# A graph-attention visit whose turn is rotated: scores first, sums last

### Which function is being tuned?

```
msg = xl[src] + xr[dst]
e   = sum_d leaky_relu(msg) * att              # per edge and head
m   = segment_max(e, dst)
p   = exp(e - m[dst])
out = segment_sum(p * xl[src], dst) / segment_sum(p, dst)
```

### Which lines change?

TensorE's order in a visit becomes: scores of `at`, exponents of `before`, then four pairs of score rows of `at`, with a half of the next visit's (`after`) destinations or sources behind each, the linear part of `after`, the sums of `before`. A row matmul contracts over the 32 partitions of its own group in place of 128. The source matmuls get `is_transpose=True`. The exponents move to the second pair's PSUM bank, so that pair waits for VectorE to have read them (`z_ready`). ScalarE's and VectorE's orders follow; a mask half is now two heads of all edges, and the one-hots are made a visit earlier, with four buffers for `oh_d`.

```diff
-            def act_both(at, before, after):
-                act_relu(at.v, 0)
-                act_factor(before.v)
-                act_relu(at.v, 1)
-                act_weights(before.v)
-                act_scores(at.v)
+            def act_both(at, before, after, then):
+                act_scores(at.par, at.v)
+                act_factor(before.par, before.v)
+                act_weights(before.v)
+                act_rows(at.v)
+                if after is not None:
+                    act_relu(after.v, 0)
+                    act_relu(after.v, 1)
...
             def dve_mask_rows(v):
-                for b in range(2):
-                    dve.wait_ge(bc_copied, 8 * v + HEADS * (b + 1))
-                    rows = score_r[:, b, :].rearrange("p (h n) -> p h n", h=HEADS)
-                    dve.tensor_tensor(rows, rows, mask[:, b * HT * P:(b + 1) * HT * P].rearrange("p (h n) -> p h n", h=1)
-                                      .broadcast_to((P, HEADS, HT * P)), ALU.add)
+                for i in range(2):
+                    dve.wait_ge(bc_copied, 8 * v + HEADS * (i + 1))
+                    rows = score_r.rearrange("p b (h n) -> p b h n", h=HEADS)[:, :, 2 * i:2 * i + 2, :]
+                    dve.tensor_tensor(rows, rows, mask.rearrange("p (b h n) -> p b h n", b=2, h=1)
+                                      .broadcast_to((P, 2, 2, HT * P)), ALU.add)
...
-            def dve_both(at, before, after):
-                if before.w is None:
-                    before.load_window(dve)
-                dve_mask_rows(before.v)
-                dve_maxima(before)
+            def dve_both(at, before, after, then):
+                for x in (before, at):
+                    if x.w is None:
+                        x.load_window(dve)
                 dve_exponents(before.v)
                 dve_weigh(before.u, before.v, 0)
                 dve_weigh(before.u, before.v, 1)
-                dve_mask(at.par, at.v)
-                dve_edge_hots(at.par)
-                if after is not None:
-                    dve_one_hots(after)
-                if at.w is None:
-                    at.load_window(dve)
-                dve_sums(before)
+                dve_mask_rows(at.v)
+                dve_maxima(at)
+                if after is not None:
+                    dve_mask(after.u)
+                dve_edge_hots(at)
+                dve_sums(before)
+                if then is not None:
+                    dve_one_hots(then)
...
-                                         start=False, stop=(t == HT - 1), skip_group_check=True)
+                                         start=False, stop=(t == HT - 1), is_transpose=True, skip_group_check=True)
...
+            def pe_score_rows(v, first=0, end=HEADS):
+                for n in range(first, end):
+                    if n == 0:
                         pe.wait_ge(e_copied, v + 1)
+                    else:
+                        pe.wait_ge(bc_copied, 8 * v + 2 * n - 1)
+                    if n == 1 and (not isinstance(v, int) or v > 0):
+                        pe.wait_ge(z_ready, v)
+                    for f in range(2):
+                        for k in (2 * n, 2 * n + 1):
+                            i, j = k // NJ, k % NJ
+                            rows, row = slice(JP * j, JP * (j + 1)), JP * j + 2 * i + f
+                            last = pe.matmul(banks(ROW_BANK[k % 3])[:, f * WJ:(f + 1) * WJ],
+                                             ident_b[rows, row:row + 1].broadcast_to((JP, P)), e_row_b[rows, :],
+                                             start=(f == 0), stop=(f == 1), skip_group_check=True)
+                            if f == 1:
+                                last.then_inc(bc_ps, 1)
...
+            def pe_rows_and_messages(at, after):
+                for n in range(HEADS):
+                    pe_score_rows(at.v, n, n + 1)
+                    if after is not None:
+                        (pe_destinations if n < 2 else pe_sources)(after, n % 2)
+                if after is not None:
+                    pe_linear(after.u, after.v)
...
-            def pe_both(at, before, after):
-                par = at.par
-                pe_destinations(par, at)
-                pe_sources(at, 0)
-                pe_sources(at, 1)
-                pe_linear(at.u, at.v)
-                pe_exponents(1 - par, before.v)
+            def pe_both(at, before, after, then):
                 pe_scores(at.v)
-                pe_sums(1 - par, before.v, 0)
-                pe_score_rows(at.v, 0, 3)
-                pe_sums(1 - par, before.v, 1)
-                pe_score_rows(at.v, 3, 2 * HEADS)
+                pe_exponents(before)
+                pe_rows_and_messages(at, after)
+                pe_sums(before.par, before.v)
```

More of the change, by code:

```diff
@@ L156, in gnn_then_peer_ffn @@
         oh_e = [carve(T * P).rearrange("p (t n) -> p t n", t=T) for _ in range(2)]
-        oh_d = [carve(CH, BF16) for _ in range(2)]
+        oh_d = [carve(CH, BF16) for _ in range(U)]
         mask = carve(CH, BF16)
@@ L161, in gnn_then_peer_ffn @@
         idx = [carve(T, I32) for _ in range(U)]
-        e_row = carve(WJ)
+        e_row = [carve(WJ) for _ in range(2)]
         e_row_b = carve(WJ, BF16)
@@ L165, in gnn_then_peer_ffn @@
         fold = carve(HEADS * HT * P, BF16).rearrange("p (h n) -> p h n", h=HEADS)
-        dcol_c = [carve(T) for _ in range(2)]
+        dcol_c = [carve(T) for _ in range(U)]
         z_e = carve(T * HEADS)
@@ L171, in gnn_then_peer_ffn @@
         m_d = carve(HEADS)
-        m_s = carve(HEADS)
+        m_s = [carve(HEADS) for _ in range(2)]
         at[0] = 0
@@ L369, in turn @@
                 at += [Visit(u, U * i + U + u, i + 1) for u in range(n)]
+                at += [None] * (2 if n == 0 else 0)
                 for u in range(U if n else U - 1):
-                    both(at[u + 1], at[u], at[u + 2] if u + 2 < len(at) else None)
+                    both(at[u + 1], at[u], at[u + 2], at[u + 3])
                 return at[U - 1]
-            front(Visit(0, 0, 0), Visit(1, 1, 0))
+            front(Visit(0, 0, 0), Visit(1, 1, 0), Visit(2, 2, 0))
             with eng.Fori(0, later) as i:
-                turn(i, 2)
+                turn(i, 3)
             last(turn(later, 0))
@@ L440, in sp_front @@
                     .then_inc(drow_in, 16)
-            run_visits(sp, lambda at, after: sp_front(at), lambda at, before, after: sp_front(at), lambda at: None)
+            run_visits(sp, lambda at, after, then: sp_front(at), lambda at, before, after, then: sp_front(at), lambda at: None)
             phase(sp, 2)
@@ L509, in pool_front @@
                                                 bass.IndirectOffsetOnAxis(ap=idx[u][:, t:t + 1], axis=0)).then_inc(g_in[u][b], 16)
-            run_visits(pool, lambda at, after: pool_front(at), lambda at, before, after: pool_front(at), lambda at: None)
+            run_visits(pool, lambda at, after, then: pool_front(at), lambda at, before, after, then: pool_front(at), lambda at: None)
             phase(pool, 2)
@@ L566, in act_relu, with act_scores, act_rows, act_factor @@
                     act.sem_inc(idx_free, 1)
-            def act_scores(v):
+            def act_scores(par, v):
                 act.wait_ge(e_ps, v + 1)
                 act.activation(e_row_b, ps[:, 4, 0:WJ], ACT.Copy)
-                act.activation(e_row, ps[:, 4, 0:WJ], ACT.Copy).then_inc(e_copied, 1)
+                act.activation(e_row[par], ps[:, 4, 0:WJ], ACT.Copy).then_inc(e_copied, 1)
+            def act_rows(v):
                 act.wait_ge(fold_done, v + 1)
                 for k in range(2 * HEADS):
+                    i, j = k // NJ, k % NJ
+                    rows = score_r[:, j // 2, :].rearrange("p (h f n) -> p h f n", h=HEADS, f=2)[:, 2 * i:2 * i + 2, j % 2, :]
                     act.wait_ge(bc_ps, 8 * v + k + 1)
-                    act.activation(score_r[:, k // HEADS, (k % HEADS) * HT * P:(k % HEADS + 1) * HT * P], banks(ROW_BANK[k % 3]), ACT.Copy)\
+                    act.activation(rows, banks(ROW_BANK[k % 3]).rearrange("p (h n) -> p h n", h=2), ACT.Copy)\
                         .then_inc(bc_copied, 1)
-            def act_factor(v):
+            def act_factor(par, v):
                 act.wait_ge(m_ready, v + 1)
-                act.activation(m_s, m_d, ACT.Exp).then_inc(ms_ready, 1)
+                act.activation(m_s[par], m_d, ACT.Exp).then_inc(ms_ready, 1)
             def act_weights(v):
@@ L584, in act_weights, with act_front @@
                 act.activation(wgt.rearrange("p t (h s) -> p (t h) s", s=SLOT)[:, :, HD], z_e, ACT.Exp).then_inc(p_ready, 1)
-            def act_front(at, after):
+            def act_front(at, after, then):
                 act_relu(at.v, 0)
                 act_relu(at.v, 1)
-                act_scores(at.v)
-            def act_both(at, before, after):
-                act_relu(at.v, 0)
-                act_factor(before.v)
-                act_relu(at.v, 1)
```

(129 more changed lines are left out.)

### What did one profiled run look like?

One profiled execution on the slowest core, in us unless ns is written; L12 is line 12 of the kernel. 1 busy time (PEld: TensorE's weight loads), 2 busy tenths in 40 slices (PEclk: granted clock), 3 DMA queues, 4 the chain that ended last, 5 costly groups with the idle time before them and its releaser, 6 DMA issues.

```text
span 1820.3 us, 27573 instructions
## 1 busy us (share of the span) xinstructions
PE 1643.6 (90%) x8989; PEld 1162.4 (64%) x9033; DVE 1310.6 (72%) x3739; ACT 440.5 (24%) x760; POOL 466.1 (26%) x466
## 2 busy tenths in 40 slices
PE   3948999999999999997879999998999999999997
PEld 2625666666666666664467877776667676676764
DVE  6655887787787788885637768677777676776864
ACT  0104444444444444441221121111010000000000
POOL 0028666666766666640000000000000000000000
PEclk9979999999999999998899999998999999999999
DMA  5024333333333333322210000132122111101131
GB/s 183 0 77 113 103 104 100 102 101 103 96 92 101 102 99 105 105 72 106 80 47 26 13 26 13 72 112 106 52 93 77 52 55 69 48 30 52 39 108 43
DMA packets 51846, 140.09 MB, mean 77 GB/s; under 512 B 14492, under 2 KB 18076, under 8 KB 51808
## 3 DMA queue, kind: packets, MB, share of 16 engines
q1 hardware_dynamic: 30688, 75.95, 12.3%
q0 software_dynamic: 21120, 63.66, 12.1%
HBM read 127.22 MB, written 12.35 MB: 77 GB/s over the span
## 4 chain that ended last, share of the span: by engine, by line
PE 47%; DVE 2%; PEld 1%; issue 1%; ACT 1%; DVEq 0%; PEldq 0%; DMA 0%; ACTq 0%; SPq 0%
PE ps L1468 14%; PE ps L1450 14%; PE ps L1413 11%; PE ps L1435 3%; PE ps L1385 2%; PE ps L1459 1%; PE ps L1422 1%; DVE arena L1164 1%; DVE arena L1172 1%; PEld ps L1450 1%; PE ps L1394 0%; PEld ps L1435 0%; ACT arena L615 0%; DVE xs L1030 0%; DVE xs L1190 0%
## 5 line engine op out<-in xcount | busy, mean ns | idle before, releaser
L508 POOL DMA_INDIRECT slot<-xl_rows,arena x176 | 205.2, 1166 | 51.1 <-issue 46.8
L1450 PE MATMUL ps<-arena,slot 128*128 (+1 forms) x960 | 212.7, 383 | 2.9 <-ACT arena L666 2.9
L1468 PE MATMUL ps<-slot,arena 128*128 128x512 f32 x480 | 210.1, 596 | 5.6 <-DVE arena L1184 3.2
L508 POOL DMA_INDIRECT arena<-xl_rows,arena x176 | 201.9, 1147 | 49.7 <-issue 45.2
L575 ACT ACTIVATE arena<-ps 128x512 bf16<-128x512 f32 x352 | 181.6, 604 | 126.8 <-PE ps L1316 126.8
L1450 PEld LDWEIGHTS ps<-arena,slot 128*128 128x128 f32 x960 | 183.4, 192 | 28.6 <-issue 3.7
L1334 PE MATMUL ps<-arena 128*128 128x260 f32 x704 | 180.9, 400 | 19.7 <-DVE arena L949 19.7
L1164 DVE SCALAR_TENSOR_TENSOR arena<-arena 128x128 f32<-128x128 f32 x640 | 171.5, 345 | 12.2 <-DMA arena<-comp_rows 8.3
L1334 PEld LDWEIGHTS ps<-arena 128*128 128x128 f32 x704 | 130.7, 195 | 60.2 <-DVE arena L949 41.5
L1468 PEld LDWEIGHTS ps<-slot,arena 128*128 128x128 f32 x480 | 91.7, 191 | 115.4 <-issue 111.3
L1172 DVE SCALAR_TENSOR_TENSOR arena<-arena 128x128 f32<-128x128 f32 x480 | 136.8, 347 | 8.9
(11 more groups left out here) (241 smaller groups left out, 2355.6 us busy)
## 6 DMA issues: line engine op xcount, KB each, us to landing
arena<-comp_rows SPq DMA_DIRECT2D x40, 576.5 KB, 3.7
arena<-in_dst SPq DMA_DIRECT2D x44, 512.0 KB, 4.2
slot<-in_down_t POOLq DMA_DIRECT2D x3, 2048.0 KB, 8.7
slot<-in_up POOLq DMA_DIRECT2D x3, 2048.0 KB, 8.2
comp_rows<-arena SPq DMA_DIRECT2D x10, 576.5 KB, 2.9
xs<-in_x SPq DMA_DIRECT2D x4, 1024.0 KB, 10.6
out<-xs SPq DMA_DIRECT2D x4, 1024.0 KB
arena<-xl_rows,arena POOLq DMA_INDIRECT x176
```

The costliest lines, as they stand in the source:

```text
L508: pool.indirect_dma_start(gath[u][:, t, :], None, xl_dram[:, :], bass.IndirectOffsetOnAxis(ap=idx[u][:, t:t + 1], axis=0)).then_inc(g_in[u ...
L1450: last = pe.matmul(banks(6, 2)[:, j * GT:(j + 1) * GT], dn_s[q][:, k, j * P:(j + 1) * P], hg[:, k, :], start=(k == 0), stop=(k == KD - 1))
L1468: last = pe.matmul(banks(2 + 2 * i + n), v_t[:, b, i * P:(i + 1) * P], up_s[q][:, b, n * 512:(n + 1) * 512], start=(b == 0), stop=(b == EB ...
```

### What were the times without the change?

| | |
|---|---|
| time, median of three (range) | 1817.01 us (1816.35 to 1817.02) |
| profiled execution: time, span | 1822.24 us, 1820.3 us |
| TensorE busy | 1643.6 us (90% of the span) |
| VectorE busy | 1310.6 us (72%) |
| ScalarE busy | 440.5 us (24%) |
| GpSimd busy | 466.1 us (26%) |
| 200 to 700 us of the span: TensorE, VectorE, ScalarE busy | 455.09, 398.91, 224.28 us of 500 |
| mean granted TensorE clock in 200 to 700 us | 0.99 |

### What was predicted before the run?

VectorE's chain was to bound each visit, with TensorE nearly full: about 14.9 us plus 1.5 us waiting for rows, 16.4, perhaps 16.0, against 15.5. Over 43 visits 20 to 40 us more: 1843 us expected, 1806 to 1864.

### Faster or slower?

Change in run time: +8.7%.

The changed kernel takes 1975.89 us (four runs, 1972.95 to 1979.37) against 1817.01 us: 1.0875 times as long, 95% interval 1.0855 to 1.0895, or 159 us more. The forecast was 1843 us, 1806 to 1864.

A forecast was written before the change was run, and what follows sets the result against it.

The forecast's parts named there:

- The wait for TensorE's exponents: VectorE's wait in each visit for the exponents on TensorE, 0.62 us, which the change was to take away.
- Slower, because VectorE would wait for the last rows: In each of 43 visits, 0.5 to 0.9 us more, 20 to 40 us in all; chance of slower 0.70.
- the forecast's sum from the clip to the last rows: Exponential, row copies, row pairs and half the sources, from VectorE's clip to the last rows copied: about 5.8 us.
- TensorE idle ahead of its second row pair: In each visit TensorE idles ahead of its second pair of rows once VectorE's chain is longer; no separate size given.
- VectorE's wait for rows: Behind the first mask half, done 4.3 us after the clip, VectorE waits about 1.5 us for the last rows.
- VectorE's own chain: VectorE's work in a visit without the wait for exponents: about 14.9 us, before the new wait for rows.
- The turned sources cost the same: TensorE's source matmuls: 16 turns of another stage take 1.91 us, half of the 32 source matmuls 1.87 us.
- the theory of late one-hots: One-hots in mid-visit end TensorE's wait; last rows copied within 5.2 us of the clip, visits 16.6 to 17.0 us.

### Why the forecast had the direction right and the size wrong

The main cause, as the runs show it: VectorE's chain sets the pace of the visits, and the change makes it idle 5.6 us in a visit where it idled 1.65. It waits 3.1 us (0.55 before) for score rows that TensorE can't finish earlier, and for 2.4 us (0.4 before) it stands bare, with nothing to do while its sequencer loads registers. The wait for TensorE's exponents that the change takes away gives back 0.7. That is 3.9 us more in each of 43 visits, 168 us; 159 were measured.

Two gates keep the rows late, and either one holds them when the other is open. The first is that TensorE's next destinations stand in front of the later rows and need one-hots that VectorE makes last in its visit, 0.3 us before it clips the exponents, or 1.0 to 2.2 us where register loads stand between the two. The second is that the second row pair waits for that clip (which caps the exponents and frees their PSUM bank) and for ScalarE's exponential behind it. With the one-hots a visit earlier alone, which also hides their register loads, the kernel took 1921.57 us, 1.0549 times the kernel before; with the rows set free of the exponents alone 1961.42, 1.0761 times; with both (loads hidden again) 1805.41, 0.990 times, where the change stands at 1.0875.

Point by point:

- Slower, because VectorE would wait for the last rows: right. With the one-hots out of the way and only the row pairs bound to the exponents, VectorE still waited 3.0 us a visit.
- The step that failed is the forecast's sum from the clip to the last rows, 5.8 us: it holds no destinations, and it puts TensorE's wait for the one-hots at nothing, without a reason. In the change's order half of the destinations stand ahead of the second row pair and half ahead of the third. The forecast had TensorE idle ahead of its second row pair, with nothing behind that but rows and sources. The change's description has the one-hots a visit earlier, but on VectorE's list they come last, and TensorE stood 4.9 to 5.4 us for them in each visit, ahead of the first destinations: 132.9 us between 200 and 700 us, against 2.2 us ahead of its row pairs. So nearly all of both halves lies behind the clip in a visit whose clip has no register load ahead of it, and there the last rows were copied 7.0 us after the clip had ended. VectorE's wait for rows, put at 1.5 us, measured 3.1. Even with the first half done early, in the kernel with the one-hots a visit earlier, the second half took up to 2.74 us behind the clip.
- VectorE's own chain, taken as 14.9 us but for the new wait: too short by 2 us. The one-hots used to follow eight queued operations, which hid the two register loads ahead of them; now they follow a drain, the kernel's own wait for the sums to be written, and 1.7 to 1.8 us lie bare, with 0.9 to 2.1 more at the clip in half of the visits. Putting the one-hots back ahead of the sums hid the former and, with 0.9 us a visit less of waiting for rows, brought the kernel to 1874.69 us. The Trainium skill's page "Perfetto Trace Analysis", section "DVE / Act Engine Instruction (TENSOR_ADD, Activation, etc)", says that the sequencer pushes an instruction to a queue and goes on to the next; that agrees with loads hidden behind eight operations and bare behind a drain.
- The sum took every matmul at the full clock. In the change TensorE was granted the lower one behind its idle time (0.83 as a mean of 200 to 700 us, 0.99 before), and six destination matmuls took up to 2.74 us where they take 1.47 at full clock. The Trainium skill's page "TensorE: Matmul & The Clock Gate", Part 1, gives an array gated to 1.2 GHz when idle and 2.4 GHz when busy, and the two durations fit those two levels.
- "The turned sources cost the same": wrong, by a count. Without the transpose flag a float32 matmul leaves two records in the trace, with it one. The forecast set 16 records of a flagged stage (16 matmuls) beside 16 records of the old sources (8 matmuls). A half of the sources now takes 1.09 us, not 1.87. The Trainium skill's page "TensorE: Matmul & The Clock Gate", Terms, calls this mode 4 times as fast for float32; here it was 1.7 times. It shortened the path that VectorE waited on, and still that path grew.

What stays open: how much of the 159 us the lower clock makes, since it never fell without idle time ahead of it. An upper estimate for the destinations: in the change a record of theirs is busy for 0.414 us (118.5 us, 286 records between 200 and 700 us), with both gates open for 0.245 (94.0 us, 384 records); twelve a visit make 2.0 us, and 43 visits 87 us if VectorE waits for all of it. So the gates start the wait, and the clock may make up to about half of what it costs. No run without the flag on the sources shows whether the flagged matmuls have a part in the lower clock: with both gates open some of the second halves of the sources took 1.97 us, at the lower level, behind 2.0 to 3.6 us of idle time and a first half at 1.09. Nor was either of the faster sources and the narrower rows run alone. And why the one-hots a whole visit earlier (1.0549) cost more than ahead of the sums (1.0304) isn't settled.

### What carries over to other kernels?

When an order is rotated, walk the list of every engine to the place where each semaphore is raised, not only the list of the engine that waits: "a visit earlier" was 0.3 us ahead of the clip that the forecast counted from. When two gates stand in a row, opening one shows little, and a run that opens both is needed before either is called harmless. And a run that lands in the forecast range isn't proof: with the one-hots moved to the middle of the visit the time fell into the 1845 to 1875 us that the theory of late one-hots had given, yet the rows came as late as ever, and other work filled the wait.

### What did the runs show of the hardware?

- Register loads on VectorE's sequencer leave the engine idle where nothing is queued ahead of them: 0.86 to 0.91 us with one, ahead of the clip (0.12 without), and 1.7 to 1.8 us with two behind the drain of the sums (0.28 without). That is 0.7 to 0.8 us for one load, an estimate from these differences. Behind eight queued operations of 1.65 us in all nothing was seen of two loads; behind one operation of 0.42 us 1.00 us of them stayed bare.
- In the change TensorE's clock was at the lower level in every visit behind 4.9 to 5.4 us of idle time: six matmuls of 512 bfloat16 columns took 2.74 us at that level (0.46 each, 1.2 GHz) and 1.47 at the other (0.245, 2.4 GHz). Shorter idle times had it too, though not each time: with the one-hots in the middle six took 2.74 us with 1.08 us of idle time right ahead. Making the one-hots a visit earlier moved the idle time from ahead of the first destinations to ahead of the second row pair, and the kernel took 1921.57 us where the smaller move ahead of the sums gave 1874.69.
- The transpose flag on a 128x128 float32 matmul halves its records and brings eight from 1.87 to 1.09 us, also where it adds into a bank that other matmuls have begun.
